# Graph layers on 16 graphs: x·v with a ones column ahead of the attention's sum, and x transposed by products at the begin

## The chip, the cores and the metric

One Trainium2 chip, all eight cores, each with two of the sixteen graphs and no exchange between the cores. The time is device time in microseconds (us) of the slowest core.

## The reference

Four layers on x (16 graphs, 512 nodes, 128 features) with one dense 512 x 512 matrix adj, each with a residual and a layer norm:

```python
def layer0(h):                       # five gated steps, same weights
    for _ in range(5):
        m = adj @ h;  av = concat([m, m])
        u3 = h @ u3_w.T + u3_b
        z = sigmoid(av @ w3_w.T + w3_b + u3);  r = sigmoid(av @ w4_w.T + w4_b + u3)
        hv = tanh(av @ w5_w.T + w5_b + (r * h) @ u5_w.T + u5_b)
        h = (1 - z) * h + z * hv
x = layernorm(x + layer0(x))
x = layernorm(x + relu(concat([x, Ax, A2x, Ax, A2x]) @ Theta1 + bias))     # x1 = A.T x, x2 = 2 A.T x1 - x
A = exp(8 * tanh((x@q) @ (x@k).T / sqrt(128) / 8)) * adj
x = layernorm(x + (A / A.sum(-1)) @ x @ v)                                 # the attention
x = layernorm(x + Chebyshev(scaled Laplacian of adj, x) with Ws + bias)
```

## The kernel before

Each core has two lanes (graphs), each lane two units of 256 nodes, so units 0 and 1 are lane 0, units 2 and 3 lane 1. Every unit has two banks of PSUM, `bank0` and `bank1`. The features stand on the 128 partitions wherever a weight is applied (`t_hi`, `t_lo`, `hT`, `m_hi`, `q_hi`), the nodes where adj or a norm is applied (`n_hi`, `n_lo`, `x_nat`). Most products take a value as a rounded part (`_hi`, type fp32r) and the remainder (`_lo`): three fast products, hi·hi, hi·lo and lo·hi, instead of one f32 product, which the trace shows as two records.

The order of the work is not written out. `STAGES` lists the stages of a unit (X0 takes in x; A0 or A mixes with adj; R and U are the two halves of a gated step; T turns h back; XA, Y, Z and ZT are a Chebyshev layer; G, S, SL, O and VT the attention), `OPS` the operations of each stage with engine and needs, and `SHARED` the work that all units share (splits of adj, weights, the Laplacian). `PLAN` and `SHARED_PLAN` give every operation a number, and `timetable` makes from these numbers one list for each engine. Each engine works through its list strictly in that order, and each operation waits on semaphores for what it needs.

The begin. SP issues the transfers in one row (L571 to L582): x of lane 0, adjT in four blocks, x of lane 1, `early_w` (all weights of layer 0, 512 KB), xT of both lanes (256 KB each, x transposed by the host), biases, the q and k weights, adj, `late_w`. TensorE multiplies ones with ones (L603, `WARMING` 8 times) until work comes. ScalarE rounds each block of adjT (L799), VectorE makes its remainder (L907), and stage A0 mixes x with each block as it comes (L639, L640, L636). From xT come `t_hi` (ScalarE, L842), `t_lo` (VectorE, L988) and `hT`, twice x (GpSimd, L1141). The weights are summed (`w sums`, L912, L915) and split into `w_hi` (L802, L805, L807) and `w_lo` (L919, L924). The first U3 product (`R u3 hi`, L625) waits for the u part of `w_lo`, the first W4 product (`R w4 hi`, also L625, with `m_hi`) for the rest of it.

The attention. G makes q_hi and q_lo from the product of q and k. A block (S for the first half of the source nodes, SL for the second) is: scores (L765 to L767, six products), tanh, exp, the mask with adjT (L1067, `masked`), the sum over the source nodes `S sum` (L775: two f32 products, 128 x 128 of `x_nat` against 256 columns of the masked scores), and GpSimd's addition of the block's two chunks (`S e_sum`, L1157). After both blocks `S e_total` (L1161) adds the blocks, `O sums` (L781) sums over the partitions with a product with two ones columns for each chunk, `O m` copies the summed x (ScalarE, L834), `O recip` inverts the sums (L1072), `V` (L789) multiplies the copied sum by v, and `norm summed` (L1029) divides and adds x.

In the middle the Laplacian is made: GpSimd and VectorE work out the degrees, SP writes and reads back their inverse roots (L586, L588), GpSimd scales the rows (L1125), ScalarE the columns (L818).

Of the kernel before, what the change touches and what calls it, by code (L numbers as in the profile page):

```python
# [38 lines left out]
PASS, TURN = 120, 232  # L39
# [30 lines left out]
    ("S scores", "pe", 2 * W, "bank0", "q_hi q_lo t_hi@{p} t_lo@{p} masked"),  # L70
# [64 lines left out]
    "G": [("G qk hi", "pe", 2 * PASS, None, "t_hi"),  # L135
# [4 lines left out]
    "SL": BLOCK + [("S e_total", "pool", POOLED, "e_total", "e_sum")],  # L140
    "O": [("O sums", "pe", 450, "bank0", "e_total"),
          ("O m", "act", COPY, "m_copied", "bank1"),
          ("O recip", "dve", 100, "recip", "bank0")],
    "VT": [("V", "pe", 2 * FULL, "bank0", "=S_sum@p m_copied recip"),
           ("norm summed", "dve", 526, "norm_steps", "bank0")] + NORM[1:] + NODES_SPLIT + X_TURNED,
# [49 lines left out]
for layer, lo in [(1, "adj lo"), (3, "lap lo")]:  # L195
    SHARED_FOR["XA hi0", FIRST_XA[layer]] = [(lo, 0), (lo, 1)]
    SHARED_FOR["XA hi1", FIRST_XA[layer]] = [(lo, 2), (lo, 3)]
SHARED_FOR["Y", FIRST_XA[1] + 1] = [("weights b", 0)]
# [1010 lines left out]
```

## Time and profile before

| | us |
|---|---|
| timed, median of 3 runs | 148.27 (146.93 to 149.17) |
| the profiled execution | 146.82 |
| its span on the slowest core, the one shown (all cores 143.7 to 145.1) | 145.1 |
| TensorE (PE) busy in the span | 133.3 (92%) |
| VectorE (DVE), ScalarE (ACT), GpSimd (POOL) | 102.7, 89.3, 65.3 |

How to read the views: the page gives sums over the span. The list of waits says which engine stood for whom. The timeline lists instructions in order of time: start, duration, engine, line, operation, what it writes and from what, shape, how many in a row (x2), and in brackets the idle time before it. Matmuls overlap: what one costs is the distance to the next start, not its duration. L12 is line 12 of the kernel before.

### The profile page before, as it was taken

The page shows a single profiled execution, that of the slowest core. Times are in us where ns is not written, and L with a number is a line of the kernel's source. Part 1 is how long each engine was busy: PE and PEld are TensorE (multiplying, and loading weights), DVE is VectorE, ACT ScalarE, POOL GpSimd, SP SyncE. Part 2 cuts the span into 40 slices and gives each one's busy share as a digit, 9 for nine tenths or more (in the row PEclk, how much of TensorE's full clock was granted, in tenths as well). Part 3 has the DMA queues.
Part 4 walks back from the last instruction along what each step waited for, and adds up shares of the span by engine and source line. Part 5 has one row for each costly group of instructions (what it writes and reads, how often), then busy time and mean ns, then how long its engine had stood idle before and what let it go on. Part 6 is the DMA issues. An engine that isn't in the chain of part 4 may idle for free.

```text
span 145.1 us, 2933 instructions; the slowest of 8 cores (143.7 to 145.1 us)
## 1 busy us (share of the span) xinstructions
PE 133.3 (92%) x1034; PEld 128.9 (89%) x1034; DVE 102.7 (71%) x327; ACT 89.3 (62%) x229; POOL 65.3 (45%) x89
## 2 busy tenths in 40 slices
PE   6679799999999959999999999999989999999950
PEld 6569698999999949999999999999979899999940
DVE  0466989879996837879799998274894990932743
ACT  3366479958886759997885754435766773353220
POOL 1004253899360199997041325230294467150311
PEclk9978999999999999999999999999999999999995
DMA  3999700000000500000000000000000000000112
GB/s 136 207 311 257 299 7 2 2 0 5 0 1 0 77 0 2 0 5 0 0 2 5 0 2 0 0 5 0 0 0 0 2 5 0 5 0 0 36 36 72
DMA packets 3134, 5.36 MB, mean 37 GB/s; under 512 B 560, under 2 KB 1200, under 8 KB 3120
## 3 DMA queue, kind: packets, MB, share of 16 engines
q1 hardware_dynamic: 3120, 5.18, 12.6%
q8 instruction: 8, 0.13, 0.4%
q14 instruction: 6, 0.05, 0.1%
HBM read 4.66 MB, written 0.53 MB: 36 GB/s over the span
## 4 chain that ended last, share of the span: by engine, by line
PE 68%; DVE 12%; DMA 10%; ACT 3%; POOL 2%; issue 1%; SPq 1%; POOLq 1%; DVEq 0%
PE bank L646 9%; PE bank L653 9%; PE bank L647 8%; PE bank L625 5%; PE bank L620 5%; PE bank L626 5%; PE bank L630 5%; PE bank L775 4%; DMA At_f<-adjT 4%; PE bank L705 4%; DMA dinv_row<-dinv_scratch 3%; DMA dinv_scratch<-deg 3%; PE bank L736 2%; PE bank L735 2%; PE bank L741 2%
## 5 line engine op out<-in xcount | busy, mean ns | idle before, releaser
L1149 POOL TENSOR_TENSOR rstd<-rstd,neg_half 128x2 f32<-128x2 f32 x16 | 11.2, 706 | 25.6 <-DVE rstd L1050 25.5
L646 PE MATMUL bank<-adjT_hi,n_hi 128*128 128x256 f32 x64 | 16.9, 289 | 0.1
L647 PE MATMUL bank<-adjT_lo,n_hi 128*128 128x256 f32 x64 | 16.5, 282 | 0.0
L979 DVE TENSOR_TENSOR q_lo<-bank,q_hi 128x256 fp32r<-128x256 f32 x24 | 10.1, 421 | 7.1 <-ACT q_hi L834 7.0
L1145 POOL TENSOR_TENSOR t_lo<-hT,t_hi 128x256 fp32r<-128x256 f32 x16 | 11.8, 743 | 7.4 <-ACT t_hi L834 7.4
L834 ACT ACTIVATE n_hi<-bank 128x256 fp32r<-128x256 f32 x24 | 9.5, 395 | 5.5 <-PE bank L736 5.2
L646 PEld LDWEIGHTS bank<-adjT_hi,n_hi 128*128 128x128 f32 x64 | 12.1, 189 | 0.2 <-issue 0.2
L834 ACT ACTIVATE m_hi<-bank 128x256 fp32r<-128x256 f32 x20 | 7.4, 385 | 7.9 <-PE bank L653 4.4
L647 PEld LDWEIGHTS bank<-adjT_lo,n_hi 128*128 128x128 f32 x64 | 12.1, 190 | 0.0
L653 PE MATMUL bank<-adjT_hi,n_lo 128*128 128x256 f32 x64 | 11.8, 284 | 0.0
L625 PE MATMUL bank<-m_hi,w_hi 128*128 128x256 f32 x40 | 11.5, 293 | 0.0
L979 DVE TENSOR_TENSOR n_lo<-bank,n_hi 128x256 fp32r<-128x256 f32 x24 | 10.0, 417 | 1.9 <-ACT n_hi L834 1.8
L620 PE MATMUL bank<-ident,hT 128*128 128x128 f32 x56 | 10.8, 274 | 0.3 <-ACT hT L881 0.3
L626 PE MATMUL bank<-m_hi,w_lo 128*128 128x256 f32 x40 | 11.1, 282 | 0.0
L834 ACT ACTIVATE q_hi<-bank 128x256 fp32r<-128x256 f32 x24 | 9.2, 385 | 2.8 <-DVE bank L999 1.9
L851 ACT ACTIVATE bank<-bank,bias 128x256 f32<-128x256 f32 x20 | 8.8, 447 | 3.5 <-PE bank L630 3.3
L979 DVE TENSOR_TENSOR m_lo<-bank,m_hi 128x256 fp32r<-128x256 f32 x20 | 8.2, 421 | 3.6 <-ACT m_hi L834 3.4
L630 PE MATMUL bank<-m_lo,w_hi 128*128 128x256 f32 x40 | 10.4, 283 | 0.0
L1055 DVE TENSOR_SCALAR x_nat<-x_nat,moments,rstd 128x128 f32<-128x128 f32 x24 | 9.2, 426 | 1.0 <-POOL rstd L1149 1.0
L858 ACT ACTIVATE bank<-bank,bias 128x256 f32<-128x256 f32 x20 | 9.1, 459 | 1.1 <-PE bank L705 1.0
L862 ACT ACTIVATE v_buf<-bank,bias 128x256 f32<-128x256 f32 x20 | 9.5, 480 | 0.2
L999 DVE SCALAR_TENSOR_TENSOR bank<-bank,hT 128x256 f32<-128x256 f32 x20 | 8.4, 428 | 1.3 <-ACT bank L851 1.1
(148 smaller groups left out, 489.7 us busy)
## 6 DMA issues: line engine op xcount, KB each, us to landing
At_f<-adjT SPq DMA_DIRECT2D x4, 256.0 KB, 6.0
A_f<-adj SPq DMA_DIRECT2D x1, 1024.0 KB, 10.5
late_raw<-late_w SPq DMA_DIRECT2D x1, 576.0 KB, 11.1
x_in<-x SPq DMA_DIRECT2D x2, 256.0 KB, 4.7
early_raw<-early_w SPq DMA_DIRECT2D x1, 512.0 KB, 7.8
xT_in<-xT SPq DMA_DIRECT2D x2, 256.0 KB, 8.4
out<-x_nat SPq DMA_DIRECT2D x4, 128.0 KB, 1.7
dinv_row<-dinv_scratch SPq DMA_DIRECT2D x1, 256.0 KB, 4.6
```

What stands on the lines that cost most here:

```text
L620: mm = pe.transpose(bank0[u][:, c * P:(c + 1) * P], src(c), ident[:])
L625: pe.matmul(dst, w_hi[:, w, :], mv_hi, start=start, stop=False)
L626: pe.matmul(dst, w_lo[:, w, :], mv_hi, start=False, stop=False)
L630: return pe.matmul(dst, w_hi[:, w, :], mv_lo, start=False, stop=stop)
L646: pe.matmul(b1, n_hi[k][:, c, :], mat_hi[:, c, own], start=start and c == 0, stop=False)
L647: pe.matmul(b1, n_hi[k][:, c, :], mat_lo[:, c, own], start=False, stop=False)
L653: mm = pe.matmul(b1, n_lo[k][:, c, :], mat_hi[:, c, own], start=False, stop=c == C - 1)
L834: act.activation(dst, src, ACT.Copy).then_inc(sig[signal][u], 1)
L862: act.activation(v_buf[u][:], b1, ACT.Tanh, bias=bias[:, BV:BV + 1]).then_inc(sig["v_tanh"][u], 1)
L979: dve.tensor_tensor(dst, src, hi.bitcast(F32), ALU.subtract).then_inc(sig[signal][u], 1)
L1145: pool.tensor_tensor(t_lo[k][:, own], hT[u][:], t_hi[k][:, own].bitcast(F32), ALU.subtract)\
L1149: pool.tensor_tensor(rstd[u][:, 1, :], rstd[u][:, 0, :], neg_half[:, 0:HC], ALU.pow)\
```

## The change

1. **At the begin** xT is no longer loaded. TensorE transposes `x_in` (`X0 turn`, two transposes for each unit into `bank0`), ScalarE copies from there, doubled, into `t_hi` and into `hT`, VectorE makes `t_lo` from those. `early_w` becomes `u_w` (128 KB, right behind adjT) and `w_w` (384 KB, behind x of lane 1). Six products of ones (`keep warm`) stand between the first and the second block of adjT, and `WARMING` goes from 8 to 7. The product of q and k waits for unit 3's `t_lo`.
2. **In the attention** stage G makes x·v ahead (`G xv`: for each chunk of 128 nodes three fp32r products of 128 columns, from `t_hi`, `t_lo` and the new splits `v_hi`, `v_lo`), ScalarE copies it into `xv`, whose columns 128 and 129 are ones. `S sum` now has the masked scores as the stationary block and the 130 columns of `xv` moving: four f32 products, and their column 128 is the sum of the weights. `S e_sum`, `S e_total`, `O sums`, `O m` and `V` go; `norm summed` reads `bank1`.
3. `PLAN`'s numbers are new throughout, so the lists of all engines change.

```diff
-PASS, TURN = 120, 232
+PASS, TURN = 120, 165
...
-    ("S e_sum", "pool", POOLED, "e_sum", "masked"),
-    ("S sum", "pe", 864, "bank1", "normed@{p} masked"),
+    ("S sum", "pe", 912, "bank1", "xv_copied@{p} masked"),
...
-    "A hi0": { 5: (22228, 22940, 23900, 24612), 9: (35396, 35876, 42092, 41612), 13: (48444, 49044, 55028, 55988),
+    "A hi0": { 5: (21422, 20777, 25187, 27107), 9: (33797, 33317, 41207, 40127), 13: (47702, 46982, 53747, 54827),
...
-WARMING = 8
+WARMING = 7
+FILLS = 6
...
+COLS = P + 2
...
+            sp.dma_start(u_raw[:], u_w).then_inc(u_loaded, 16)
             sp.dma_start(x_in[1][:], x[1]).then_inc(x_loaded[1], 16)
-            sp.dma_start(early_raw[:], early_w).then_inc(early_loaded, 16)
-            for k in range(LANES):
-                sp.dma_start(xT_in[k][:], xT[k]).then_inc(xT_loaded[k], 16)
+            sp.dma_start(w_raw[:], w_w).then_inc(w_loaded, 16)
...
+                if what == "keep warm":
+                    for n in range(FILLS):
+                        pe.matmul(bank0[HALVES + n % HALVES][:, 0:P], ones[:], ones[:], start=True, stop=True)
                 if what == "qk":
+                    pe.wait_ge(sig["t_lo"][QK_UNIT], 1)
                     pe.wait_ge(qk_loaded, 16)
...
+                if op == "X0 turn":
+                    pe.wait_ge(x_loaded[k], 16)
+                    pe.wait_ge(ident_ready, 1)
+                    turn(lambda c: x_in[k][:, h_of(u) * HC + c, :])
...
+                if op == "G xv":
+                    if at.first(op, FIRST_XA[1] + 4):
+                        pe.wait_ge(v_lo_ready, 1)
+                    wait("t_lo")
+                    for c in range(HC):
+                        s = slice(c * P, (c + 1) * P)
+                        at_c = slice(own.start + c * P, own.start + (c + 1) * P)
+                        pe.matmul(bank0[u][:, s], t_hi[k][:, at_c], v_hi[:], start=True, stop=False)
+                        pe.matmul(bank0[u][:, s], t_hi[k][:, at_c], v_lo[:], start=False, stop=False)
+                        mm = pe.matmul(bank0[u][:, s], t_lo[k][:, at_c], v_hi[:], start=False, stop=True)
+                    mm.then_inc(sig["bank0"][u], 1)
...
+                    wait("xv_copied")
...
-                    wait("normed", source)
+                    pe.wait_ge(consts_ready, 2 + UNITS)
+                    wait("xv_copied", source)
                     wait("masked")
                     for c in range(HC):
-                        n = layer * HC + c
-                        mm = pe.matmul(b1, x_nat[source][:, c, :], e_buf[layer][u][:, c, :], start=n == 0,
-                                       stop=n == C - 1)
+                        for n in range(HC):
+                            first = layer == 0 and c == 0 and n == 0
+                            mm = pe.matmul(bank1[u][:, n * COLS:(n + 1) * COLS], e_buf[layer][u][:, c, n * P:(n + 1) * P],
+                                           xv[source][:, c, :], start=first, stop=layer == 1 and c == HC - 1,
+                                           skip_group_check=True)
...
-                if op == "O sums":
...
-                if op == "V":
...
                 if op == "X0 t_hi":
-                    act.wait_ge(xT_loaded[k], 16)
-                    act.activation(t_hi[k][:, own], xT_in[k][:, own], ACT.Copy, scale=2.0)\
-                        .then_inc(sig["t_hi"][u], 1)
+                    wait("bank0")
+                    act.activation(t_hi[k][:, own], b0, ACT.Copy, scale=2.0).then_inc(sig["t_hi"][u], 1)
+                if op == "X0 hT":
+                    wait("bank0")
+                    act.activation(hT[u][:], b0, ACT.Copy, scale=2.0).then_inc(sig["hT_copied"][u], 1)
...
+                if op == "G xv copy":
+                    wait("bank0")
+                    copy("xv_copied", xv[u][:, :, 0:P], b0.rearrange("p (c d) -> p c d", c=HC))
-                if op in ("XA m", "O m"):
+                if op == "XA m":
...
+            for u in range(UNITS):
+                dve.memset(xv[u][:, :, P:P + 2], 1.0).then_inc(consts_ready, 1)
...
                 if op == "O recip":
-                    wait("bank0")
-                    dve.reciprocal(recip[u][:], bank0[u][:, 0:2 * HC].rearrange("p (c t) -> p c t", t=2)[:, :, 0])\
+                    wait("bank1")
+                    dve.reciprocal(recip[u][:], bank1[u][:, 0:HC * COLS].rearrange("p (c t) -> p c t", t=COLS)[:, :, P])\
```

The three places on which the prediction rests. TensorE's list before, at the begin, around the first U3 products (bank_0 to bank_3 are the units' banks; the lines with adjT are the mix A0, `t_hi,w_hi` is U3):

```order
L608 MATMUL bank_3<-qk_raw 128x128
L639 MATMUL bank_3<-adjT_hi,n_hi 128x256
L640 MATMUL bank_3<-adjT_hi,n_lo 128x256
L639 MATMUL bank_2<-adjT_hi,n_hi 128x256
L640 MATMUL bank_2<-adjT_hi,n_lo 128x256
L625 MATMUL bank_0<-t_hi,w_hi 128x256
L626 MATMUL bank_0<-t_hi,w_lo 128x256
```

The same place in TensorE's list now (L637 is a transpose, L642 and L643 are U3):

```order
L637 MATMUL bank_2<-ident,x_in 128x128 x2
L637 MATMUL bank_3<-ident,x_in 128x128 x2
L653 MATMUL bank_1<-adjT_lo,n_hi 128x256
L653 MATMUL bank_0<-adjT_lo,n_hi 128x256
L642 MATMUL bank_0<-t_hi,w_hi 128x256
L643 MATMUL bank_0<-t_hi,w_lo 128x256
L642 MATMUL bank_1<-t_hi,w_hi 128x256
L643 MATMUL bank_1<-t_hi,w_lo 128x256
L656 MATMUL bank_2<-adjT_hi,n_hi 128x256
L657 MATMUL bank_2<-adjT_hi,n_lo 128x256
```

U3 of lane 0 moved from behind most of lane 1's mix to ahead of it; from there to the first W4 product the list now has 27 products, 19 of them of lane 1's mix, and five of the mix and the q·k product come behind that W4.

VectorE's list before, behind the last block of adjT (the adjT_lo row):

```order
L907 TENSOR_TENSOR adjT_lo<-At_f,adjT_hi 128x512 x4
L983 SCALAR_TENSOR_TENSOR n_lo<-x_in,n_hi 128x256 x2
L979 TENSOR_TENSOR m_lo<-bank_1,m_hi 128x256
L979 TENSOR_TENSOR m_lo<-bank_0,m_hi 128x256
L912 TENSOR_TENSOR w_sum<-early_raw 128x384
L915 TENSOR_TENSOR w_sum<-w_sum 128x128
L924 SCALAR_TENSOR_TENSOR w_lo<-early_raw,w_hi 128x128 x2
```

VectorE's list there now:

```order
L942 TENSOR_TENSOR adjT_lo<-At_f,adjT_hi 128x512 x3
L959 SCALAR_TENSOR_TENSOR w_lo<-u_raw,w_hi 128x128 x2
L1022 SCALAR_TENSOR_TENSOR n_lo<-x_in,n_hi 128x256 x2
L1018 TENSOR_TENSOR t_lo<-hT,t_hi 128x256
L947 TENSOR_TENSOR w_sum<-w_raw 128x384
L950 TENSOR_TENSOR w_sum<-w_sum 128x128
```

The u part of w_lo moved ahead of n_lo and m_lo, and the sums of the w part ahead of m_lo. Behind them stand the five bias operations, one m_lo and the rest of w_lo.

TensorE's list before in the attention, around unit 1's second S sum (bank_1; L781 is `O sums`, `e_buf,x_nat` S sum, `t_hi,w_hi` lane 1's G):

```order
L775 MATMUL bank_1<-e_buf,x_nat 128x256 x2
L625 MATMUL bank_2<-t_hi,w_hi 128x256
L626 MATMUL bank_2<-t_hi,w_lo 128x256
L781 MATMUL bank_0<-ones,kept 128x2 x2
L630 MATMUL bank_2<-t_lo,w_hi 128x256
```

The same place now, with the six products of unit 3's G xv (L779 to L781) and the new S sum (L812):

```order
L779 MATMUL bank_3<-v_hi,t_hi 128x128
L780 MATMUL bank_3<-v_lo,t_hi 128x128
L781 MATMUL bank_3<-v_hi,t_lo 128x128
L779 MATMUL bank_3<-v_hi,t_hi 128x128
L780 MATMUL bank_3<-v_lo,t_hi 128x128
L781 MATMUL bank_3<-v_hi,t_lo 128x128
L812 MATMUL bank_1<-xv,e_buf 128x130 x4
```

Lane 1's G now carries six narrow products for each unit, and behind unit 1's second S sum neither O sums nor V comes.

## Rows read from the trace of the kernel before

**Rows 1.** The page: busy us of each engine, share of the span, instructions.

```profile
PE 133.3 (92%) x1034; PEld 128.9 (89%) x1034; DVE 102.7 (71%) x327; ACT 89.3 (62%) x229; POOL 65.3 (45%) x89
```

**Rows 2.** Waits of TensorE: us in total, times, longest us.

```profile
PE bank L639 <- ACT adjT_hi L799: 2.0, 1, 2.0
PE bank L625 <- ACT q_hi L834: 1.6, 1, 1.6
...
PE bank L765 <- DVE gates L1067: 0.7, 2, 0.4
```

**Rows 3.** Busy time by window: engines' us (instructions), PEclk the granted clock, DMA share, GB/s.

```profile
9.40:12.20 2.80, 2.80 (x15) 2.80 (x15) 1.73 (x4) 1.13 (x4) 0.03 (x1) 0.50 1.08 301
```

**Rows 4.** Timeline of the begin: ScalarE, VectorE, GpSimd, TensorE.

```profile
9.22 0.63 ACT L799 ACTIVATE adjT_hi<-At_f 128x512 fp32r<-128x512 f32 x1 [0.18 <-DMA At_f<-adjT]
...
12.70 0.31 ACT L805 ACTIVATE w_hi<-early_raw 128x128 fp32r<-128x128 f32 x1
...
13.10 1.03 ACT L842 ACTIVATE t_hi<-xT_in 128x256 fp32r<-128x256 f32 x3
...
9.07 1.50 DVE L907 TENSOR_TENSOR adjT_lo<-At_f,adjT_hi 128x512 fp32r<-128x512 f32 x2 [0.15 <-ACT adjT_hi L799]
10.49 0.75 DVE L983 SCALAR_TENSOR_TENSOR n_lo<-x_in,n_hi 128x256 fp32r<-128x256 f32 x2
...
13.25 0.55 DVE L912 TENSOR_TENSOR w_sum<-early_raw 128x384 f32<-128x384 f32 x1
...
14.34 1.31 DVE L924 SCALAR_TENSOR_TENSOR w_lo<-early_raw,w_hi 128x128 fp32r<-128x128 f32 x2
...
15.91 0.28 DVE L929 TENSOR_TENSOR w_lo<-bank,w_hi 128x128 fp32r<-128x128 f32 x1
16.11 0.54 DVE L919 SCALAR_TENSOR_TENSOR w_lo<-w_sum,w_hi 128x384 fp32r<-128x384 f32 x1
...
18.07 0.15 DVE L934 TENSOR_TENSOR cols<-cols 128x1 f32<-128x1 f32 x1
...
13.37 2.13 POOL L1141 TENSOR_TENSOR hT<-xT_in 128x256 f32<-128x256 f32 x3 [0.58 <-DMA xT_in<-xT]
...
15.71 0.39 PE L625 MATMUL bank<-t_hi,w_hi 128*128 128x256 f32 x1 [0.99 <-DVE w_lo L924]
...
17.34 0.28 PE L625 MATMUL bank<-m_hi,w_hi 128*128 128x256 f32 x1
```

**Rows 5.** The transfer of the weights: its issue in SP's queue; KB, us to landing.

```profile
3.56 0.43 SPq L576 DMA_DIRECT2D early_raw<-early_w  x1
...
early_raw<-early_w SPq DMA_DIRECT2D x1, 512.0 KB, 7.8
```

**Rows 6.** Timeline of TensorE in the attention.

```profile
107.01 1.03 PE L775 MATMUL bank<-gates,x_nat 128*128 128x256 f32 x4
107.88 1.03 PE L775 MATMUL bank<-e_buf,x_nat 128*128 128x256 f32 x4
...
110.50 0.50 PE L781 MATMUL bank<-ones,kept 128*128 128x2 f32 x4
...
111.06 0.28 PE L765 MATMUL bank<-q_hi,t_hi 128*128 128x256 f32 x1
111.18 0.28 PE L766 MATMUL bank<-q_hi,t_lo 128*128 128x256 f32 x1
...
111.78 0.61 PE L789 MATMUL bank<-late_raw,m_f 128*128 128x128 f32 x4
112.22 0.51 PE L781 MATMUL bank<-ones,kept 128*128 128x2 f32 x4
```

**Rows 7.** Timeline of TensorE: the transposition of a unit and the product behind it.

```profile
72.40 0.38 PE L620 MATMUL bank<-ident,hT 128*128 128x128 f32 x2
72.54 0.36 PE L630 MATMUL bank<-t_lo,w_hi 128*128 128x256 f32 x1
```

**Rows 8.** Timeline of ScalarE: the first scaling of the Laplacian.

```profile
52.52 0.72 ACT L818 ACTIVATE A_f<-A_f,deg 128x512 f32<-128x512 f32 x1 [1.78 <-POOL A_f L1130]
```

More of the change, by code:

```diff
@@ L69 @@
 BLOCK = [
-    ("S scores", "pe", 2 * W, "bank0", "q_hi q_lo t_hi@{p} t_lo@{p} masked"),
+    ("S scores", "pe", 2 * W, "bank0", "q_hi q_lo t_hi@{p} t_lo@{p} masked xv_copied"),
     ("S tanh", "act", PAIR, "s_tanh", "bank0"),
@@ L134 @@
             ("norm stats", "dve", 385, "norm_steps", "bank0")] + NORM[2:],
-    "G": [("G qk hi", "pe", 2 * PASS, None, "t_hi"),
+    "G": [("G xv", "pe", 2 * W // 2 + 36, "bank0", "t_lo"),
+          ("G xv copy", "act", COPY, "xv_copied", "bank0"),
+          ("G qk hi", "pe", 2 * PASS, None, "t_hi"),
           ("G qk lo", "pe", PASS, "bank1", "=G_qk_hi t_lo"),
@@ L139 @@
     "S": BLOCK,
[L140 to L145, printed above, removed]
+    "SL": BLOCK,
+    "VT": [("O recip", "dve", 100, "recip", "bank1"),
+           ("norm summed", "dve", 640, "norm_steps", "recip")] + NORM[1:] + NODES_SPLIT + X_TURNED,
 }
 CHUNKS = range(4)
-ADJT_AT, EARLY_AT, BIASES_AT, QK_AT, LATE_AT = (4700, 6900, 7700, 8300), 11400, 12200, 12400, 19500
-ARRIVES = {"X0 n_hi": (3700, 9700), "X0 t_hi": (12300, 12700), "X0 hT": (12300, 12700)}
+ADJT_AT, U_AT, W_AT, BIASES_AT, QK_AT, LATE_AT = (4600, 7200, 8000, 8900), 9400, 11600, 11800, 12200, 19500
+ARRIVES = {"X0 n_hi": (3900, 10200), "X0 turn": (3900, 10200)}
 SHARED = {}
@@ L211 @@
 SHARES_PORT = {
-    "X0 n_lo", "X0 t_lo", "norm var_eps", "norm normed", "adjT lo", "w sums", "w lo", "u lo", "biases", "positive",
+    "X0 n_lo", "norm var_eps", "norm normed", "adjT lo", "w sums", "w lo", "u lo", "biases", "positive",
     "safe a", "safe b", "dinv", "negative",
@@ L325 @@
-    "u lo": (12249,), "w hi": (13381,), "w lo": (14104,), "w sums": (11499,), "weights a": (19500,),
-    "weights b": (32360,),
+    "adj hi": (20608, 22679, 23352, 25329,), "adj lo": (22600, 25380, 28160, 30940,),
+    "adjT hi": (4778, 7200, 8000, 8900,), "adjT lo": (5450, 7872, 8672, 9572,), "biases": (12579,),
+    "degree": (25935, 28220, 31379, 34764,), "diagonal": (24720, 27500, 30280, 33060,), "dinv": (37984,),
+    "dinv row": (38084,), "keep warm": (6540,), "lap diagonal": (46094, 48984, 51874, 56094,),
@@ L417, in graph @@
         start[key] = arrives
+    at = {(name, j): i for i, ((name, *_), j) in enumerate(LIST)}
+    for u in range(HALVES):
+        nodes["keep warm", 0][2].append((u, at["A rest0", 1]))
+        nodes[HALVES + u, at["X0 turn", 0]][2].append(("keep warm", 0))
+    nodes["qk", 0][2].append((QK_UNIT, at["X0 t_lo", 0]))
     return nodes, start
@@ L464, with resnorm_gnn @@
 RAW_W4, RAW_W3, RAW_W5 = 0, 1, 2
-RAW_U3, RAW_U5, EARLY = 6, 7, 8
+RAW_W, RAW_U3, RAW_U5, RAW_U = 6, 0, 1, 2
 THETA, WS, V_W, LATE = 0, 5, 8, 9
 BIASES = 7
-WARMING = 8
+WARMING = 7
+FILLS = 6
 BR, BZ, BV = range(3)
 B_REL, B_OUT = 5, 6
+COLS = P + 2
 DEG, POSITIVE, ZERO, SAFE, POW, DINV, NEG_DINV = range(7)
-def resnorm_gnn(nc, x, xT, adj, adjT, early_w, qk_w, late_w, biases, out):
+def resnorm_gnn(nc, x, adj, adjT, u_w, w_w, qk_w, late_w, biases, out):
     lanes, _, C, D = x.shape
@@ L559, in cut, with h_of @@
             return slice(h * HN, (h + 1) * HN)
+        def h_of(u):
+            return u % HALVES
         def chunks(u):
@@ L987, in emit @@
                     wait("t_hi")
-                    dve.scalar_tensor_tensor(t_lo[k][:, own], xT_in[k][:, own], 2.0, t_hi[k][:, own].bitcast(F32),
-                                             ALU.mult, ALU.subtract).then_inc(sig["t_lo"][u], 1)
+                    wait("hT_copied")
+                    low("t_lo", t_lo[k][:, own], hT[u][:], t_hi[k][:, own])
                 if op == "A m_lo":
```

123 lines of the change are left out of this document (56 added, 67 removed), and 168 rows, old and new, of tables (PLAN, SHARED_PLAN).

## The prediction

> **What bounds the kernel now.** I read the page first. TensorE is busy for 92% of the span [rows 1]. So the question is what the change does to TensorE's own work, and to the few times it stands still. The list of its waits names those: 2.0 us for the second block of adjT, 1.6 us for a q_hi, 0.7 us in two pieces, the longer 0.4, for the masked scores [rows 2]. Apart from these it runs without a gap from the first U3 product at 15.71 us [rows 4] to the last transposes. So what a product costs there goes into the time in full, and what the begin gains is kept, if nothing later ends at an hour of its own.
>
> **The begin, before.** Three things hold it. First, the granted clock between 9.4 and 12.2 us is 0.50, the 1.2 GHz level, with 15 matmuls in 2.8 us [rows 3]; the 2.0 us in which TensorE stood for adjT's second block [rows 2] lie shortly before. Second, VectorE and ScalarE serve their rows in order: behind adjT's last block stand lane 0's m_hi and m_lo, so the u weights are converted only at 12.70 us and the w sums made at 13.25 us, although their transfer, issued at 3.56 us, landed 7.8 us later, at about 11.4 us [rows 4, 5]. Third, the two u_lo operations take 1.31 us together (14.34 us) beside GpSimd's doubling of xT (13.37 to 15.50 us); a 128x128 operation of the same engine takes 0.28 us a little later (15.91 us) [rows 4]. So U3 starts at 15.71 us, and the first W4 product, which needs w_lo (16.11 + 0.54 us), at 17.34 us [rows 4].
>
> **The begin, after.** Wide steps, from rows 4 unless named. adjT's blocks are ahead of everything as before, so I keep their times: ScalarE ends the last at 9.22 + 0.63 = 9.85 us, VectorE its rest at 9.07 + 1.50 = 10.57 us. The u weights are now 128 KB right behind adjT; ScalarE turns to them at 9.85 us (two of 0.31 us, 10.47 us). VectorE then has, in the order shown: two u_lo (0.28 each without GpSimd beside them, up to 0.66 with: take 0.28), two n_lo (0.75), one t_lo (0.38, half of that pair), the w sums (0.55 and 0.28), five bias operations (under 0.15 each, 0.5 in a row), one m_lo (0.38), w_lo (0.54): 10.57 + 0.56 + 0.75 + 0.38 + 0.83 + 0.5 + 0.38 + 0.54 = 14.5 us. The w part ends after the same 2,048 KB as the old block of weights, so it still lands near 11.4 us [rows 5], and is used at 12.3 us. TensorE does not hold this up: from U3 at about 11.2 us it has 27 products of 256 columns ahead of W4, which start 0.12 us apart (111.06 and 111.18 us [rows 6]): 3.2 us, so 14.4 us. W4 starts at about 14.6 us instead of 17.34: 2.7 us earlier. Not all is gain: five products of lane 1's adjT mix (0.6 us) and the q·k product (0.2 us) now come behind W4, one t_lo product (0.1 us) comes ahead. Gain 2.7 - 0.7 = **2.0 us**. Ends: 0.6 us if the slow clock stays (a rival below), 2.4 us if each of VectorE's 13 operations here is 0.03 us shorter.
>
> What costs nothing there, and under which cover. The eight transposes of x: lane 0's four run while TensorE waits for adjT anyway (the 2.0 us wait), lane 1's four stand between two mixes while u_lo is not yet there; without that cover 8 x 0.11 = 0.9 us. The six filling products: they stand in the same 2.0 us; a 128-wide f32 product is 0.22 us at full clock (V's two take 0.44 us, 111.78 to 112.22 us [rows 6]), so 1.3 us. ScalarE gets eight operations (t_hi and hT from the bank) for four removed; lane 0's four are done before adjT's second block comes. From 10.47 us on it has two n_hi, lane 1's four, two m_hi and w_hi, nine at 0.34 us each (three t_hi took 1.03 us [rows 4]): 13.6 us, and VectorE wants w_hi at 14.0. This cover is thin, 0.4 us. The ones columns: four tiny memsets ahead of VectorE's first n_lo, which waits for x anyway. The xT transfers go (512 KB), so adj and late_w land earlier; only GpSimd waits for them, not TensorE. The q·k product now waits for unit 3's t_lo, and behind it stand q_hi products of unit 0; that t_lo is two operations behind w_lo on VectorE (14.5 + 2 x 0.38 = 15.3 us), and TensorE has 19 products of 0.12 us between W4's start and it (16.9 us).
>
> **The attention, removed.** Per unit: the sums' two products of two columns, and V. The sums' four records begin at 110.50 us, one product of 256 columns (0.12 us) follows, and the next starts at 111.06: 0.56 - 0.12 = 0.44 us. V's four records: 111.78 to 112.22 us, 0.44 us [rows 6]. Four units: 3.5 us. The old S sum is two f32 products of 256 columns, 107.01 to 107.88 us, 0.87 us; eight of them: 7.0 us [rows 6]. Together 10.5 us.
>
> **The attention, added.** The new S sum is four f32 products of 130 columns: eight records at V's 0.11 us times 130/128, 0.90 us; eight of them: 7.2 us. G xv is six products of 128 columns in the fp32r form, 24 in all, and before has none of that form narrower than 256. Bounds by rows: the two records of a transposition start 0.07 us apart (two from 72.40, the next at 72.54 us [rows 7]), so 1.7 us; a whole f32 product of 128 columns is 0.22 us, so 5.3 us. I take 0.11 us: each has its own stationary block, and a record with its own block costs 0.11 us in V with 128 columns and just as much in the sums with two columns, so the block's load sets it [rows 6]. 24 x 0.11 = 2.6 us. Net 7.2 + 2.6 - 10.5 = **-0.7 us** (from -1.6 to +2.0).
>
> On this price the Trainium skill has a rule, in TensorE: Matmul & The Clock Gate, Back-to-back issue gap: pairs of load and product with 128 columns sustain about 81 ns each. By it the 24 would be an estimated 1.9 us instead of 2.6, and the sum 0.7 us lower; the rows of before, with 0.11 us for records of 128 and of 2 columns, do not bear it out, and I go by them.
>
> **The waits of the attention.** TensorE stands twice for the masked scores, 0.4 us in lane 0 and 0.3 us in lane 1 [rows 2]. Lane 0's stays: S sum again follows scores by one block of scores and two smaller things. Lane 1's goes: unit 3's G xv (0.66 us) and a longer row of work stand there now. **-0.3 us**. GpSimd's e_sum and e_total, ScalarE's copy of the sum and the wait for the sums go too; they were hidden by other units' products, so I give nothing for them. G xv copy replaces the copy of m. The scores' new wait for it is covered: unit 0's G xv is a dozen products ahead.
>
> **The 1.6 us for q_hi stay.** ScalarE stands in front of its first scaling of the Laplacian (idle 1.78 us until 52.52 us), which comes at the end of two transfers, and q_hi is behind it [rows 8]. The degrees, the transfers and the products in between all move together. 0, between -0.4 and +0.4.
>
> **Sum.** 2.0 + 0.7 + 0.3 = 3.0 us off the profiled execution's 146.82 us (145.1 of span and 1.7 around it): 143.8 us. That execution was quicker than all three timed runs, whose median is 148.27 us; taken from that: **145.3 us**. This is 2.0% less, right at the 2% that a measurement of this kernel can tell from no change.
>
> **Rivals.**
> - The slow clock stays in lane 0's mix in spite of the fills, or ScalarE's eight operations make w_hi late. For it: 0.50 in that stretch now [rows 3]. Against: the 2.0 us pause is filled. 2.8 us at half the clock are 1.4 us of work at full; lane 0's mix ends that much later, and the start keeps 0.6: 148.27 - 1.6 = 146.7 us.
> - The narrow fp32r products run at the f32 product's 0.22 us: attention +2.0 instead of -0.7, so 148.0 us. For it: no row of that form and width. Against: f32 makes two records of it, fp32r one.
> - The other side, slower: as above, and their load of 0.11 us is not hidden, 0.33 us each. 24 x 0.33 + 7.2 - 10.5 = +4.6, with -2.0 and -0.3: +2.3, 150.6 us. From 0.24 us per product on the change loses. Against: V's records hide theirs.
> - More: 0.07 us per such product (-1.0), both masked waits gone (-0.4): 148.27 - 4.4 = 143.9 us.
>
> **Chances.** Forecast 0.50 (own range 144.3 to 146.4), clock or ScalarE 0.22, narrow products 0.10, slower 0.04, more 0.14. Beyond 2% faster lie 0.30 of the forecast's 0.50, all of the more, 0.03 of the first rival: 0.47. Slower by over 2%: the 0.04, and 0.01 of the narrow. Within 2%: 0.48. The range leaves out the slower rival and the ends: 142.9 to 148.0 us.
>
> **What would show it.** Right: U3's first product near 11.2 us and W4's near 14.6; a granted clock near 1 from 9.4 to 12.2 us; 0.66 us per G xv, 0.90 per S sum; one masked wait of about 0.4 us; a wait of about 1.6 us for q_hi near 50 us. Wrong: new waits of TensorE in 14 to 25 us, where unit 3 now comes last, or a G xv over 1.3 us.

## The result, and the profile after

The changed kernel took 146.06 us (median of 20 runs, 145.34 to 147.1), the kernel before beside it 147.63 us (20 runs, 146.24 to 149.17). The ratio is 0.991 with a 95% interval of 0.9884 to 0.9936: faster by 0.9%, clear of no change, but by less than the 2% that the prediction names as its bound, and about half of the 2.0% forecast (the medians differ by 1.57 us). The profiled execution took 146.78 us, a long one of its kernel, as that of before was a short one; so both have a longest span of 145.1 us, and the spans by core tell more. The view of the cores, kernel after (before: 143.7 to 145.1 us on all eight):

```profile
core 0: 141.5 us, clock 0.989
core 1: 142.4 us, clock 0.992
core 2: 143.4 us, clock 0.981
core 3: 144.6 us, clock 0.983
core 4: 144.4 us, clock 0.982
core 5: 143.8 us, clock 0.983
core 6: 145.1 us, clock 0.984
core 7: 141.8 us, clock 0.992
```

Three cores (0, 1 and 7) are 2 to 3 us quicker than before, with a mean clock near 0.99; five have 0.98 and are between 1.1 us quicker and 0.6 us slower. The other executions show the same two groups. Over the 20 timed ones, 73 of 160 cores have a mean clock of 0.977 to 0.985 and a span of 143.9 us on average, the others 0.987 to 0.999 and 142.2 us, and the slowest core is one of the first group in all 20. To be held against [rows 1, 2], the page of the kernel after, which is that of core 6:

```profile
PE 135.5 (93%) x1076; PEld 132.7 (91%) x1076; DVE 102.4 (71%) x332; ACT 90.1 (62%) x234; POOL 53.8 (37%) x73
```

and the list of waits (us in total, times, longest us):

```profile
PE bank L642 <- ACT q_hi L862: 1.9, 1, 1.9
...
PE bank L656 <- ACT adjT_hi L824: 0.6, 1, 0.6
PE bank L637 <- DVE hT L1055: 0.4, 1, 0.4
PE bank L812 <- DVE e_buf L1106: 0.4, 1, 0.4
```

The 2.0 us for adjT and one of the two masked waits are gone, the one for q_hi has grown from 1.6 to 1.9, and a wait of 0.4 us for hT is new (L637, at 24.7 to 26.6 us over the cores). The 0.6 us for adjT_hi is new too: it is a pause ahead of the first block of adjT. ScalarE stands longer in front of the Laplacian's first scaling than in [rows 8], q_hi is behind it (kernel after, core 6):

```profile
52.55 0.72 ACT L846 ACTIVATE A_f<-A_f,deg 128x512 f32<-128x512 f32 x1 [2.17 <-POOL A_f L1169]
53.18 0.36 ACT L862 ACTIVATE q_hi<-bank 128x256 fp32r<-128x256 f32 x1
```

What comes behind the wait for q_hi shows in the windows of the same core (columns as in [rows 3]):

```profile
9.40:12.20 2.80, 2.80 (x21) 2.80 (x21) 1.95 (x5) 1.28 (x5) 0.00 (x0) 1.00 0.77 224
54.00:56.00 2.00, 2.00 (x15) 2.00 (x15) 1.18 (x4) 1.66 (x6) 2.00 (x4) 0.74 0.00 0
56.00:58.00 2.00, 2.00 (x11) 2.00 (x11) 0.93 (x4) 1.05 (x3) 2.00 (x3) 0.50 0.00 0
58.00:62.00 4.00, 4.00 (x35) 4.00 (x34) 3.02 (x9) 3.73 (x11) 4.00 (x5) 0.95 0.01 2
```

The wait ends at 53.60 us. From about 55.0 to 58.4 us the granted clock is 0.50, the 1.2 GHz level; products that start 0.12 us apart before and after then stand 0.21 us apart:

```profile
55.26 0.42 PE L663 MATMUL bank<-adjT_hi,n_hi 128*128 128x256 f32 x1
55.48 0.41 PE L664 MATMUL bank<-adjT_lo,n_hi 128*128 128x256 f32 x1
55.69 0.41 PE L663 MATMUL bank<-adjT_hi,n_hi 128*128 128x256 f32 x1
```

In the kernel before no core shows that. Over the cores of the kernel after:

| core | 0 | 1 | 2 | 3 | 4 | 5 | 6 | 7 |
|---|---|---|---|---|---|---|---|---|
| wait for q_hi, us | 1.3 | 0.9 | 2.1 | 1.9 | 1.8 | 2.6 | 1.9 | 0.7 |
| clock falls behind it | no | no | yes | yes | yes | yes | yes | no |
| first U3 product, us | 11.55 | 12.79 | 11.09 | 12.45 | 12.32 | 11.04 | 12.94 | 12.40 |

The begin, TensorE on core 6:

```profile
6.15 0.58 PE L656 MATMUL bank<-adjT_hi,n_hi 128*128 128x256 f32 x1 [0.56 <-ACT adjT_hi L824]
6.53 0.42 PE L657 MATMUL bank<-adjT_hi,n_lo 128*128 128x256 f32 x1
6.75 0.41 PE L656 MATMUL bank<-adjT_hi,n_hi 128*128 128x256 f32 x1
...
7.60 2.76 PE L621 MATMUL bank<-ones 128*128 128x128 f32 x12
10.01 0.56 PE L656 MATMUL bank<-adjT_hi,n_hi 128*128 128x256 f32 x1
...
10.59 0.29 PE L656 MATMUL bank<-adjT_hi,n_hi 128*128 128x256 f32 x1
10.71 0.28 PE L657 MATMUL bank<-adjT_hi,n_lo 128*128 128x256 f32 x1
...
12.94 0.28 PE L642 MATMUL bank<-t_hi,w_hi 128*128 128x256 f32 x1
...
16.17 0.28 PE L642 MATMUL bank<-m_hi,w_hi 128*128 128x256 f32 x1
```

and the same on core 2:

```profile
6.22 0.28 PE L656 MATMUL bank<-adjT_hi,n_hi 128*128 128x256 f32 x1
6.34 0.28 PE L657 MATMUL bank<-adjT_hi,n_lo 128*128 128x256 f32 x1
...
6.95 1.50 PE L621 MATMUL bank<-ones 128*128 128x128 f32 x12
8.20 0.36 PE L656 MATMUL bank<-adjT_hi,n_hi 128*128 128x256 f32 x1
```

Read the distance of the starts: 0.21 us on core 6 and 0.12 on core 2. The twelve records of the six fills take 2.41 us on the one (7.60 to 10.01) and 1.25 us on the other (6.95 to 8.20). So core 6 works at half rate until about 10.6 us, although its window from 9.4 us reads 1.00. Cores 0, 2 and 5 are at full rate from the first block on, the other five come up at 9.6 to 10.6 us. Block 1 was not waited for: ScalarE began the roundings of blocks 1 and 2 on core 6 at 6.79 us, ahead of the fills:

```profile
6.79 1.24 ACT L824 ACTIVATE adjT_hi<-At_f 128x512 fp32r<-128x512 f32 x2
```

From U3 (12.94 on core 6) to W4 (16.17) it is 3.21 to 3.24 us on every core.

The attention on core 6:

```profile
111.11 0.22 PE L779 MATMUL bank<-v_hi,t_hi 128*128 128x128 f32 x1
...
111.73 1.11 PE L812 MATMUL bank<-xv,gates 128*128 128x130 f32 x8
112.59 0.36 PE L642 MATMUL bank<-t_hi,w_hi 128*128 128x256 f32 x1
```

A G xv costs 111.73 - 111.11 = 0.62 us, an S sum 112.59 - 111.73 = 0.86 us.

For the experiments each core's span is cut in three: until the first W4 product; from there to the second layer's first product (adj_hi with n_hi, near 80 us); from there to the end. The stretches are means over eight cores of one profiled execution, in us. The ratios leave out slow executions (over 1.5% above the fastest of their kernel, or with one half of the chip behind the other), among them the profiled ones of experiments 1 (145.87 us) and 8 (144.7 us):

| kernel | ratio to before (95%) | until W4 | W4 to layer 2 | layer 2 to end |
|---|---|---|---|---|
| before | 1 | 16.96 | 62.74 | 64.73 |
| after | 0.991 (0.9884 to 0.9936) | 15.30 | 64.83 | 63.25 |
| 1 no fills | 0.985 (0.980 to 0.990) | 15.33 | 63.69 | 63.28 |
| 2 scaling later | 0.978 (0.975 to 0.982) | 15.42 | 62.84 | 63.28 |
| 3 both of these | 0.9785 (0.9745 to 0.982) | 14.57 | 62.83 | 63.27 |
| 4 before, scaling later | 1.004 (1.001 to 1.007) | 17.16 | 63.05 | 64.69 |
| 5 wait filled, 14 | 0.993 (0.990 to 0.9965) | 15.34 | 65.07 | 63.33 |
| 6 wait filled, 7 | 0.987 (0.984 to 0.9895) | 14.99 | 63.78 | 63.30 |
| 7 longer begin | 0.993 (0.990 to 0.996) | 15.69 | 63.67 | 63.33 |
| 8 gap filled | 0.974 (0.971 to 0.976) | 14.70 | 62.81 | 63.26 |
| 9 attention alone | 1.016 (1.011 to 1.020) | 16.73 | 64.02 | 64.59 |
| 10 begin alone | 1.016 (1.010 to 1.022) | 14.55 | 62.95 | 67.86 |
| 11 gap filled, three fills | 0.973 (0.968 to 0.979) | 14.21 | 62.82 | 63.27 |
| 12 gap filled, no fills | 0.9735 (0.969 to 0.978) | 14.34 | 62.84 | 63.25 |

The last stretch differs by at most 0.34 us between the cores of one kernel; the second by up to 3.6 us where TensorE waits for q_hi.

### The profile page after: what moved, and what is told of

It reads as the page before. It is cut to its first block, busy times and chain, and to the rows that moved or that the text cites. A ratio compares the mean times of both kernels' runs of the same rounds, so it can differ in the third digit from the quotient of the medians.

```text
span 145.1 us, 3026 instructions; the slowest of 8 cores (141.5 to 145.1 us)
## 1 busy us (share of the span) xinstructions
PE 135.5 (93%) x1076; PEld 132.7 (91%) x1076; DVE 102.4 (71%) x332; ACT 90.1 (62%) x234; POOL 53.8 (37%) x73
## 3 DMA queue, kind: packets, MB, share of 16 engines
q1 hardware_dynamic: 2976, 4.66, 11.6%
## 4 chain that ended last, share of the span: by engine, by line
PE 66%; DVE 14%; ACT 7%; DMA 6%; POOL 2%; issue 2%; POOLq 1%; DVEq 0%; ACTq 0%
PE bank L670 7%; PE bank L664 7%; PE bank L663 7%; PE bank L637 5%; PE bank L812 5%; PE bank L642 4%; PE bank L647 4%; PE bank L643 4%; DMA dinv_scratch<-deg 3%; DMA dinv_row<-dinv_scratch 3%; PE bank L724 3%; PE bank L759 2%; PE bank L758 2%; PE bank L616 2%; PE bank L764 2%; DVE stats L1080 2%
## 5 line engine op out<-in xcount | busy, mean ns | idle before, releaser
L1184 POOL TENSOR_TENSOR rstd<-rstd,neg_half 128x2 f32<-128x2 f32 x16 | 11.2, 702 | 38.8 <-DVE rstd L1089 38.7
L664 PE MATMUL bank<-adjT_lo,n_hi 128*128 128x256 f32 x64 | 17.0, 289 | 0.0
L670 PE MATMUL bank<-adjT_hi,n_lo 128*128 128x256 f32 x64 | 12.7, 291 | 0.0
L642 PE MATMUL bank<-m_hi,w_hi 128*128 128x256 f32 x40 | 11.7, 297 | 0.0
L637 PE MATMUL bank<-ident,hT 128*128 128x128 f32 x56 | 10.7, 276 | 0.8 <-DVE hT L1055 0.4
L643 PE MATMUL bank<-m_hi,w_lo 128*128 128x256 f32 x40 | 11.1, 284 | 0.0
L670 PEld LDWEIGHTS bank<-adjT_hi,n_lo 128*128 128x128 f32 x64 | 10.0, 198 | 0.0
## 6 DMA issues: line engine op xcount, KB each, us to landing
A_f<-adj SPq DMA_DIRECT2D x1, 1024.0 KB, 10.5
```

What stands on the lines that cost most here:

```text
L637: mm = pe.transpose(bank0[u][:, c * P:(c + 1) * P], src(c), ident[:])
L642: pe.matmul(dst, w_hi[:, w, :], mv_hi, start=start, stop=False)
L643: pe.matmul(dst, w_lo[:, w, :], mv_hi, start=False, stop=False)
L664: pe.matmul(b1, n_hi[k][:, c, :], mat_lo[:, c, own], start=False, stop=False)
L670: mm = pe.matmul(b1, n_lo[k][:, c, :], mat_hi[:, c, own], start=False, stop=c == C - 1)
L1184: pool.tensor_tensor(rstd[u][:, 1, :], rstd[u][:, 0, :], neg_half[:, 0:HC], ALU.pow)\
```

## The experiments

After the first look the theory was: the Laplacian ends at an hour of its own, so the start's gain turns into a longer wait for q_hi; behind that wait the clock falls; and the fills cost more than they save. The rivals: the fills are needed to hold the clock, and the wait or the fall has another source.

**1. No fills.**

```diff
-FILLS = 6
+FILLS = 0
```

> The changed kernel without its six fills (12 records, 2.41 us between the products of block 0 and those of block 1 on its slowest core). Theory: the fills stand on TensorE's own path and run at half rate, so without them block 1 begins near 7.7 us instead of 10.0, the first U3 product comes 0.6 to 1.6 us earlier than its 12.94 and W4 0.3 to 1.2 us earlier than its 16.17; the wait for q_hi near 51 us grows by the same, so the end moves by -0.8 to 0 us: ratio to before 0.985 to 0.993. Rival (the fills hold the clock up): without them lane 0's mix runs at half rate for longer than until 10.6 us, as in the kernel before, U3 stays at 12.9 or later, ratio 0.992 to 1.000.

Measured: 0.985, the theory's best case, but not in the theory's way. In the profile U3 came at 11.2 to 13.2 us, on average at 12.06 as in the kernel after (12.07). So the start gained nothing, and what was gained lies in the second stretch: the clock fell behind the wait for q_hi on one core instead of five. Four cores began at full rate; three of them waited 0.5 to 1.0 us for block 1 and were then at half rate until 11.1 to 11.6 us. Two that began at half rate reached U3 at 11.2 and 11.3 us, without the fills' 2.4 us; two others stayed at half rate until 12.9 and 13.8 us. In this profile the fills do both things that were argued, and these cancel.

**2. The Laplacian's scaling planned later.**

```diff
-SHARED["dinv row", 0] = ("dma", 5500, [("dinv", 0)], 0)
+SHARED["dinv row", 0] = ("dma", 8300, [("dinv", 0)], 0)
```

> The changed kernel with one number of its tables altered: the transfer of the inverse roots of the degrees is planned 8300 ns long instead of 5500, so ScalarE takes up the scaling of the Laplacian three to four operations later, behind r_tanh and q_hi of lane 1. Theory: the wait of TensorE for q_hi (1.9 us at 51.6 on the slowest core, 0.7 to 2.6 over the cores) falls under 0.8 us on every core, the granted clock stays at 1.00 in 54 to 60 us, and the time falls by 1.3 to 3 us under the changed kernel's: ratio to before 0.971 to 0.983. Rival: the wait only goes to the next operation behind the scaling, or to the Laplacian's own products, and the ratio stays within 0.987 to 0.994.

Measured: 0.978, 143.93 us, as the theory had it. ScalarE's order, slowest core, against [rows 8]:

```profile
52.54 0.39 ACT L862 ACTIVATE q_hi<-bank 128x256 fp32r<-128x256 f32 x1 [0.50 <-DVE bank L1038]
52.82 0.45 ACT L888 ACTIVATE bank<-bank,bias 128x256 f32<-128x256 f32 x1
53.18 0.73 ACT L846 ACTIVATE A_f<-A_f,deg 128x512 f32<-128x512 f32 x1
```

and its windows:

```profile
50.00:54.00 4.00, 4.00 (x37) 4.00 (x35) 2.58 (x7) 2.73 (x8) 3.93 (x5) 1.00 0.00 0
54.00:58.00 4.00, 3.78 (x31) 3.48 (x30) 2.36 (x7) 3.97 (x11) 3.93 (x5) 1.00 0.01 2
```

q_hi now stands ahead of the scaling, ScalarE waits for no transfer, and the clock stays at 1.00 on all cores. The second stretch is 62.80 to 62.87 us on every core, where the kernel after has 62.9 to 66.3.

**3. Both edits.**

> Both edits: no fills, and the Laplacian's scaling planned later. Theory: with no fixed hour behind it the start's gain reaches the end, so this kernel is 0.3 to 1.2 us under the one with the later scaling alone: ratio to before 0.963 to 0.980. Rival: the fills hold the clock, and the two kernels with the later scaling are the same within 0.3 us, or this one is the slower.

Measured: 143.91 us, the same as the later scaling alone (143.93): the rival. Without a wait behind it, too, the six fills were worth nothing that could be measured.

**4. The kernel before with the same number altered** (the diff of experiment 2).

> The kernel before with the same one number altered (the transfer of the inverse roots planned 8300 ns long instead of 5500), nothing of the change in it. Theory: its cores wait 0.7 to 1.6 us for q_hi near 52 us and none loses the clock behind it, so the later scaling takes 0.5 to 1.2 us off, ratio 0.992 to 0.997; against the changed kernel with the same alteration (0.978) the change is then worth 1.4 to 1.9%, where it measured 0.9% without. Rival: the scaling's place was as dear in the kernel before as in the changed one, the ratio is 0.98 to 0.985, and the change is worth no more with it than without.

Measured: 1.004; the theory's gain did not come. The wait for q_hi is gone on all cores, yet the second stretch is 62.76 to 63.61 us, no shorter than before (62.07 to 63.05). On four cores another fall is in it: TensorE stood 1.7 to 2.3 us for the q and k weights until 14.4 to 14.9 us, and behind that the granted clock was 0.50 from 15.1 us on one core and from 15.8 to 16.0 us on the three others, until 18.5 to 19.4 us. On the other four the stretch is 62.76 to 62.84 us. Before, cores 0 to 3 have 61.36 to 61.45 us without the wait. So the other place of the scaling costs some 1.4 us in small pieces, about as much as the wait of 0.7 to 1.6 us; which pieces, stays open. In the changed kernel the other place costs only 0.6 us (62.8 against 62.2 without the wait), and of the 2.8 us that its slowest core won in the second stretch by experiment 2 (65.6 to 62.8), 1.5 are the fall of the clock, as shown below. With this number in both kernels the change measures 0.978 / 1.004 = 0.974 instead of 0.991; the 1.004 has the four cores' other fall in it, so how much of the difference is the change's is open.

**5. The wait filled with 14 idle products.**

```diff
+STALL_FILLS = 14
...
                 if op == "U u5 hi":
+                    if at.j == 11 and u == HALVES:
+                        for n in range(STALL_FILLS):
+                            pe.matmul(bank1[u + 1][:, HN:HN + P], ones[:], ones[:], start=True, stop=True)
                     wait("q_hi")
```

> The changed kernel with 14 products of 128 columns, whose results nobody reads, put ahead of the wait for q_hi of lane 1's first half in the third step (near 51.5 us): the wait stays, but TensorE works for some 1.6 us of it. Theory: the wait itself is not shortened, the clock no longer falls behind it (granted 1.00 in 54 to 60 us on all cores), and the time falls by 1.0 to 1.8 us under the changed kernel's: ratio to before 0.979 to 0.985. Rival: the lower clock behind the wait comes from something else than the idle engine, it stays on some cores, and the ratio stays within 0.988 to 0.995.

Measured: 0.993, the rival's number for a reason that is not the rival's. TensorE, slowest core:

```profile
51.60 3.29 PE L730 MATMUL bank<-ones 128*128 128x128 f32 x28
54.65 0.36 PE L643 MATMUL bank<-q_hi,w_hi 128*128 128x256 f32 x1
...
55.78 0.28 PE L665 MATMUL bank<-adjT_lo,n_hi 128*128 128x256 f32 x1
55.91 0.28 PE L664 MATMUL bank<-adjT_hi,n_hi 128*128 128x256 f32 x1
```

14 f32 products are 28 records and took 3.05 us, not the 1.6 for which they were sized, so they outlasted the wait. The clock stayed up on all eight cores (starts 0.12 us apart at 55.8 us, where the kernel after has 0.21). The second stretch is 65.04 to 65.12 us on every core; less the 3.05 us it is 62.0, close to the 62.2 that cores 0, 1 and 7 of the kernel after take without their wait. So the products cost as much as the wait and the fall had.

**6. The same with 7 products.**

> As the kernel with 14 idle products ahead of the wait for q_hi, but with 7 (two records of 0.11 us each: 1.54 us, where 14 took 3.05 and outlasted the wait by about 1 us). Theory: q_hi arrives when it did, 0.2 to 1.1 us of wait are left on the cores that waited 1.8 to 2.6, the clock stays up, and from W4 to the second layer's first product it takes 62.9 to 64.2 us on every core instead of up to 66.3: ratio to before 0.978 to 0.986. Rival: the clock falls on some cores all the same, or the 14 products gained nothing for another reason than their length: ratio 0.988 to 0.995.

Measured: 0.987, between the two ranges. The clock stayed up on all cores, and the second stretch is 63.5 to 64.4 us: 62.0 + 1.54 for the products, and 0.6 of wait on the one core with the 64.4. No work was taken out and 1.54 us of it were added, and by the ratios the kernel is 0.4% quicker than the changed one; the two intervals just overlap.

**7. A longer begin**, ten fills instead of six (`FILLS = 10`).

> The changed kernel with ten fills at the begin instead of six: 0.9 us more of useless work ahead of block 1 (up to 1.7 where it goes at half rate). Theory: the Laplacian ends at an hour of its own, so a later start shortens the wait for q_hi by as much, most cores come under the waits behind which the clock fell, and the kernel is not slower but 0.5 to 1.6 us faster than the changed one: ratio to before 0.980 to 0.988, U3 0.9 us later at 11.9 to 13.9. Rival: all that follows moves with the start, the wait for q_hi and the fall of the clock with it, and the kernel is 0.9 to 1.7 us slower than the changed one: ratio 0.996 to 1.003.

Measured: 0.993, between the two. The theory's hour fell by the trace: VectorE makes the inverse roots 24.9 us after W4 on all cores, here and in the kernel after, whether W4 comes at 14.3 or at 16.6. The Laplacian moves with the start. In this profile the waits were 0.7 to 1.9 us and the clock fell on no core, not even behind 1.9.

**8. The gap ahead of block 0 filled**, with the later scaling of experiment 2.

```diff
+GAP_FILLS = 2
...
+                if op == "A in0" and u == HALVES - 1:
+                    for n in range(GAP_FILLS):
+                        pe.matmul(bank0[HALVES + n % HALVES][:, 0:P], ones[:], ones[:], start=True, stop=True)
                 if op[:-1] in ("A in", "A rest"):
```

> The changed kernel with the Laplacian's scaling planned later, and two idle products more, ahead of block 0's first product, where TensorE waits 0.56 us or more for adjT_hi on every core. Theory: on the cores where the clock comes up only near 10 us (5 of 8 in the changed kernel's profile) it is the gap ahead of block 0 that keeps it down; with the gap filled all cores reach U3 by 11.0 to 11.8 instead of 11.0 to 13.0, and the slowest core gains 1 us or more on the kernel with the later scaling alone: ratio 0.966 to 0.974. Rival: the hour at which the clock comes up does not depend on this gap; U3 still lies anywhere from 11 to 13.3, and the ratio is 0.976 to 0.983.

Measured: 0.974, 142.77 us (143.93 without the two products), the theory. TensorE on core 1:

```profile
4.25 1.06 PE L638 MATMUL bank<-ident,x_in 128*128 128x128 f32 x4
5.11 0.89 PE L684 MATMUL bank<-ones 128*128 128x128 f32 x4
5.88 0.39 PE L657 MATMUL bank<-adjT_hi,n_hi 128*128 128x256 f32 x1
6.11 0.28 PE L658 MATMUL bank<-adjT_hi,n_lo 128*128 128x256 f32 x1
```

The two products end where the pause of 0.56 us ended, and from 6.1 us on the starts are 0.12 us apart. Seven cores reach U3 at 10.9 to 11.5 us; on the eighth adjT's first block came 1.3 us later, TensorE stood 1.9 us, the clock fell behind that, and U3 came at 13.6.

**9. The attention's part alone**, in the kernel before. The order's numbers are those of before up to the second layer's norm and those of after behind it, shifted to meet.

> The kernel before with the attention's part of the change alone (x·v with a ones column, the sum of the node products turned round, no division stage of its own); the begin is the old one. Theory: from the second layer's first product to the end the changed kernel takes 63.25 us on every core and the kernel before 64.71, and this part brings just that: 1.46 us, ratio 0.987 to 0.993, which is all of what the whole change measured (0.991). Rival (the prediction's sum: attention 1.0, start 2.0): 0.6 to 1.1 us, ratio 0.992 to 0.997.

Measured: 1.016, slower; neither. **10. The begin's part alone**, joined the other way round.

> The kernel before with the begin's part of the change alone (x transposed by matmuls, weights in two parts, six fills); the attention is the old one. Theory: U3 and W4 are earlier by 1.2 to 3 us, but the wait for q_hi near 52 us grows, the clock falls behind it on some cores of most executions, and nothing or little is left at the end: ratio 0.996 to 1.004. Rival (the prediction's sum: the start's 2.0 us reach the end): ratio 0.984 to 0.990.

Measured: 1.016, slower; neither. Both say little of the parts, and the table says why. The last stretch of the first is 64.59 us where the changed kernel has 63.25 with the same operations; that of the second is 67.86 us where the kernel before has 64.73 with the same operations. The first had lost 1.3 us ahead of the seam as well: in the second stretch ScalarE's list is no longer that of before, and TensorE stood 0.2 to 1.7 us for n_hi near 55 us. So a joined order cost more than the part could bring, and the worth of each part alone stays open. One thing does follow from the second: its W4 came at 14.55 us and its second layer at 77.5 us, 2.2 us earlier than before, with waits for q_hi of 0.7 to 2.0 us and no fall of the clock. So the start's gain is not eaten by the Laplacian as such.

**11 and 12. The gap filled, with three fills and with none behind block 0** (`FILLS = 3`, `FILLS = 0` in experiment 8).

> The fastest kernel so far (two idle products ahead of block 0, six behind it, the Laplacian's scaling planned later: 0.974) with three behind it instead of six. Theory: with the clock up at 6 us each costs 0.21 us of TensorE's own time, block 1's adjT_hi is there at 7.6, and three fewer give 0.3 to 0.6 us where adjT came early: ratio 0.969 to 0.973. Rival: block 1 comes later than that on some core of nearly every execution, or the clock falls in the wait, and nothing is gained: 0.973 to 0.980.

> As the same kernel with none behind block 0. Theory: TensorE waits 0.5 us or more for block 1's adjT_hi on most cores with a fast clock, the clock falls behind that wait on some of them as it did on 5 of 8 such cores where the fills were left out, and U3 goes to 11.8 or later there: ratio 0.974 to 0.982. Rival: the fills only cost, and the kernel is 0.5 to 1.0 us faster than with six: ratio 0.967 to 0.971.

Measured: 0.973 and 0.9735, medians 142.58 and 142.75 us beside experiment 8's 142.77: the rival for the three; for none, a number just below the theory's range, and U3 at 10.6 to 11.6 us on all cores, which speaks against the theory. (By the clock's column the "5 of 8" in that expectation is 4.) With the gap filled the fills behind block 0 make no difference. TensorE in the first, core 3:

```profile
4.99 0.61 PE L684 MATMUL bank<-ones 128*128 128x128 f32 x4
5.88 0.39 PE L657 MATMUL bank<-adjT_hi,n_hi 128*128 128x256 f32 x1 [0.28 <-ACT adjT_hi L828]
6.10 0.28 PE L658 MATMUL bank<-adjT_hi,n_lo 128*128 128x256 f32 x1
```

These three versions beat both kernels, by 2.6% and 1.7%. Over all profiles with the new begin, 33 of 64 cores were at full rate in block 0 without the two products ahead of it; the other 31 came up between 9.5 and 13.8 us. With them 19 of 24 were, and the other five came up by 7.1 us.

## Why the prediction had the sign and the range, and half the size

**The start, 2.0 us: mis-sized, by the rival's mechanism.** "U3 at about 11.2 us" and "W4 at about 14.6" came true on cores 0, 2 and 5 (U3 11.04 to 11.55, W4 14.25 to 14.78); the 3.2 us between them were 3.23, so W4 is not held by VectorE or ScalarE. On the other five U3 came at 12.3 to 12.9. The step that failed is that the fills stand under cover at 0.22 us each: on these five cores they cost about 0.40 each, on the other three 0.21, and on core 6 block 1 would have been ready before they were done: adjT came earlier than taken over from before, where its last block was begun at 9.22 us [rows 4] and now at 8.81. Nor had any term the pause of 0.56 us ahead of block 0, which experiments 8, 11 and 12 show to decide the begin; the six products stand behind that block. That the slow clock "stays in lane 0's mix in spite of the fills" was a rival, at 0.22. The sign of a granted clock near 1 from 9.4 to 12.2 us came true in the column and not in the products. Core 6 gains 17.34 - 16.17 = 1.17 us against the slowest core of before, the mean core 1.66, where 2.7 were forecast. The postponed work, 0.7, was 1.0: TensorE comes to the wait for q_hi 35.57 us after W4 (eight cores within 0.07), before 34.6 on cores 0 to 3. (Cores 4 to 7 of before took 34.9 to 35.0; their granted clock was 0.81 from about 22 to 27 us.) The 0.4 us wait for hT is in it and had not been forecast; it ends at 24.7 us on cores 2 and 5, inside the 14 to 25 us where the prediction named new waits as a sign of being wrong. With the gap ahead of block 0 filled, experiment 11 has W4 at 13.9 to 14.6 us on every core: 2.75 us earlier than before on average, less 1.0, near the 2.0 of the prediction.

**"The 1.6 us for q_hi stay ... 0, between -0.4 and +0.4": the step that failed.** They do move together, as argued, but not quite: the inverse roots come 24.9 us after W4 instead of 23.6 (cores 0 to 3 of before), TensorE's own work in between grew by only 1.0, and the two transfers took 8.0 to 10.0 us up to GpSimd's first row (before 8.4 to 9.3). The wait is 1.66 us on the mean core instead of 1.15, 0.7 to 2.6 over the cores. That alone is a little beyond the bound of 0.4. What no term had is what follows it: the clock falls on five of eight cores. The second stretch less the wait is 63.70 to 63.75 us on these and 62.19 to 62.27 on the three others, so one fall costs 1.5 us. Experiments 2, 5 and 6 take the fall away in two different ways: by removing the wait, and by filling it. In 2 and 6 the time follows; in 5 the 14 products are too long. Over all 19 timed executions of these three no core has a mean clock under 0.988, where 73 of 160 are at 0.985 or less in the kernel after. On the slowest core the fall eats more than the start had gained.

**The attention, -0.7 and -0.3: right in its steps, and a little too small.** G xv took 0.62 us (forecast 0.66), an S sum 0.86 (forecast 0.90): 4 x 0.62 + 8 x 0.86 - 10.5 = -1.1; one masked wait of 0.4 is left, as said. The last stretch is 1.48 us shorter. The 24 narrow products took 2.5 us, 0.103 each. The Trainium skill's 81 ns (TensorE: Matmul & The Clock Gate, Back-to-back issue gap) would have made them an estimated 1.9 us; the trace decides.

**The sum.** Mean core: -1.66 until W4, +2.09 in the second stretch, -1.48 in the last: -1.05 us; the medians differ by 1.57. The time missing from the forecast has three parts on the mean core: the start gained 1.0 us less until W4, the wait grew by 0.5, and the fall cost 1.5 on five cores of eight, 0.9. The attention brought 0.5 more than forecast, and that the time still lies in the range is in part this luck. Gains of the forecast's size stand in the experiments: with the fall and the wait avoided, 0.978; with the slow begin avoided too, 0.974. That the fall costs 1.5 us is shown by the two groups of cores and by experiments 2, 5 and 6; that the pause ahead of block 0 decides the begin, by 8, 11 and 12. The worth of each part of the change alone is not shown: it was read from the stretches.

## What to carry to other kernels

A wait has two prices, the time that it lasts and the clock that it may cost behind it; where the bounding engine stands for a transfer whose duration varies by 2 us (here 8.0 to 10.0), price both, and look at all cores, since the slowest sets the time, and in the kernel after it was in each of 20 executions one with the lower mean clock. When filling an engine to hold its clock, fill the pause that comes first, and only the pause: two products there did what six behind the next block did not. An order joined from two tables did not try a part of the change alone here: in the last stretch alone the joined orders cost 1.3 and 3.1 us.

## What was not expected of the hardware

- Of nine waits for q_hi of 1.80 us or more near 50 us, in the profiles of before, after and experiments 1, 7 and 10, six were followed by a fall of the granted clock, of 30 shorter ones none. Waits of 1.80, 1.91 and 2.05 us left it up, one of 1.83 did not; the length alone does not decide. Elsewhere it decides even less: at the begin of experiment 1 the clock fell behind waits of 0.5 to 1.0 us on three cores.
- At the begin the granted clock's column reads 1.00 while products start 0.21 us apart, as they do where it reads 0.50 (55.26 and 55.48 us on core 6, and 0.12 at full clock). There only the distance of the starts tells the clock. The Trainium skill (TensorE: Matmul & The Clock Gate, Part 1: The HAM clock gate (the "warmup" mystery)) says that the throttled state is the default, that activity releases it, and that one and the same kernel meets the release at different places from run to run. The spread over the cores of one execution agrees with that: at full rate by 6.1 us on cores 0, 2 and 5, at 9.6 to 10.6 on the others.
